# Two readings out of PSUM per bank, and the column sums of h on VectorE, in an eight-core graph attention kernel

### What is the reference?

```python
xp = jnp.einsum('bnd,do->bno', x, W_proj)
xh = xp.reshape(B, N, H, k).transpose(0, 2, 1, 3)
a_src = jnp.einsum('bhnk,hk->bhn', xh, W_att[:, :k])
a_dst = jnp.einsum('bhnk,hk->bhn', xh, W_att[:, k:])
scores = a_src[:, :, :, None] + a_dst[:, :, None, :] + b_att[None, :, None, None]
scores = jax.nn.leaky_relu(scores, negative_slope=NEG_SLOPE)
scores = jnp.where(mask, scores, NEG_INF)
att = jax.nn.softmax(scores, axis=-1)
out = jax.nn.relu(jnp.einsum('bhij,bhjk->bhik', att, xh))
...
x = _layernorm(x + _L0_gnn_ref(...), axis=-1)
x = _layernorm(x + _L1_gnn_ref(...), axis=-1)
```

### What was edited?

The neg sum of a row is multiplied by one row factor, the ratio of the two old ones, and added to the pos sum, which is left without a factor: `read_far` multiplies the neg part of a bank out of PSUM, `read_near` adds the pos part out of PSUM to it and writes `total` (now in two buffers). The addition of the whole head (`total` from `sums`) goes. The constant bound moves from the combination to the denominator (`inv_bound`, one more small GpSimd instruction a unit), and layer 0's ReLU from the residual to the combination. The sum of h over the eight node tiles, 14 GpSimd additions a unit, becomes two `tensor_reduce` instructions on VectorE, at slots 27 and 35; the mean moves from slot 33 to 37 and most of the fill instructions to later slots.

```diff
+BANK_TILES = 3
...
+        args = sb("args", [P, 3, T, H], fp32)
+        pvq = [sb(f"pvq{q}", [P, 3, T, H], fp32) for q in range(B)]
...
+        inv_bound = [sb(f"inv_bound{q}", [P, 1], fp32) for q in range(B)]
...
-        sums = sb("sums", [P, T, 2, KD], fp32)
-        total = sb("total", [P, T, KD], fp32)
+        far = [sb(f"far{k}", [P, BANK_TILES, KD], fp32) for k in range(2)]
+        total = [sb(f"total{k}", [P, T, KD], fp32) for k in range(2)]
...
-        SUM_AT = [[-1] + [3 * t for t in range(1, T)], [36 + 3 * t for t in range(T)], *([s + 3 for s in HIGH_AT[n]] for n in (2, 3))]
+        SUM_LOW, SUM_HIGH = 27, 35
...
-        MEAN = 33
-        FILL = [36, 37, 38, 39, 41, 43, 57, 58]
+        MEAN = 37
+        FILL = [41, 43, 44, 45, 46, 47, 57, 58]
...
+                nc.gpsimd.tensor_scalar(inv_bound[q][:, :], scale[q][:, :], 1.0 / TOP, None, ALU.mult).then_inc(bounds, 1)
...
-            def sum_tile(u, t):
-
-                q = graph(u)
-                if t == 0:
-                    return
-                pool.wait_ge(low_copied, T * u + t + 1)
-                pool.wait_ge(high_copied, T * u + t + 1)
-                if t == 1:
-                    wait(pool, mean_ps, u)
-                else:
-                    pool.wait_ge(summed, (T - 1) * u + t - 1)
-                total = h_sum[:, :].rearrange("p (h o) -> p h o", h=H)
-                first = h_ones[q][:, 0, :, 0:K] if t == 1 else total
-                for heads in (slice(0, HEADS_HALF), slice(HEADS_HALF, H)):
-                    both = nc.gpsimd.tensor_tensor(total[:, heads], first[:, heads], h_ones[q][:, t, heads, 0:K], ALU.add)
-                both.then_inc(summed, 1)
...
-                    for it in range(T):
-                        if unit_job(SUM_AT, u, T * h + it) is not None:
-                            sum_tile(*unit_job(SUM_AT, u, T * h + it))
...
-                nc.vector.tensor_tensor(args[:, 2], d, top, ALU.subtract)
+                nc.vector.tensor_tensor(args[:, 1], d, top, ALU.subtract)
                 nc.vector.tensor_tensor(zt[:, :, :], s, top, ALU.add).then_inc(guard, 1)
                 dve.wait_ge(guard, G_ARGS * u + G_ZT)
-                nc.vector.tensor_scalar(args[:, 0], zt[:, :, :], 1.0 - SLOPE, 0.0, ALU.mult, ALU.min)
-                nc.vector.tensor_scalar(args[:, 1], zt[:, :, :], SLOPE - 1.0, 0.0, ALU.mult, ALU.min)
-                nc.vector.tensor_scalar(args[:, 3], args[:, 2], SLOPE, None, ALU.mult).then_inc(guard, 1)
+                nc.vector.tensor_scalar(args[:, 0], zt[:, :, :], SLOPE - 1.0, 0.0, ALU.mult, ALU.min)
+                nc.vector.tensor_scalar(args[:, 2], args[:, 1], SLOPE, None, ALU.mult).then_inc(guard, 1)
...
-            def read_acc(G, it):
+            def read_far(G, it):
 
                 n, a, b = acc_group(G, it)
                 if it != b - 1:
                     return
                 u, h = divmod(G, H)
                 dve.wait_ge(attended, T * G + b)
-                factor = uvpq[graph(u)][:, 0:2, a:b, h:h + 1].rearrange("p k t a -> p t k a")
-                nc.vector.tensor_tensor(sums[:, a:b],
-                                        acc[n % ACCS][:, 0:(b - a) * W2].rearrange("p (t k c) -> p t k c", k=2, c=KD),
-                                        factor.to_broadcast([P, b - a, 2, KD]), ALU.mult).then_inc(acc_read, 1)
+                wait(dve, acc_read, n - 1)
+                factor = pvq[graph(u)][:, 0, a:b, h:h + 1].to_broadcast([P, b - a, KD])
+                parts = acc[n % ACCS][:, 0:(b - a) * W2].rearrange("p (t k c) -> p t k c", k=2, c=KD)
+                nc.vector.tensor_tensor(far[n % 2][:, 0:b - a, :], parts[:, :, 1, :], factor, ALU.mult).then_inc(far_read, 1)
+
+            def read_near(G, it):
+
+                n, a, b = acc_group(G, it)
+                if it != b - 1:
+                    return
+                dve.wait_ge(far_read, n + 1)
+                parts = acc[n % ACCS][:, 0:(b - a) * W2].rearrange("p (t k c) -> p t k c", k=2, c=KD)
+                nc.vector.tensor_tensor(total[G % 2][:, a:b, :], parts[:, :, 0, :], far[n % 2][:, 0:b - a, :], ALU.add)\
+                  .then_inc(acc_read, 1)
 
             def weights(G, tiles, step):
 
                 u, h = divmod(G, H)
-                q, s = graph(u), sums
-                ct = tiles.stop - tiles.start
+                q = graph(u)
                 dve.wait_ge(acc_read, acc_group(G, tiles.stop - 1)[0] + 1)
-                nc.vector.tensor_tensor(total[:, tiles, :], s[:, tiles, 0, :], s[:, tiles, 1, :], ALU.add)\
-                  .then_inc(dens, 1)
+                dve.wait_ge(bounds, BOUNDS * (u + 1))
+                nc.vector.tensor_scalar(den[:, tiles, :], total[G % 2][:, tiles, K:KD], inv_bound[q][:, 0:1], TINY,
+                                        ALU.mult, ALU.max).then_inc(dens, 1)
                 dve.wait_ge(dens, step + 1)
-                nc.vector.tensor_scalar(den[:, tiles, :], total[:, tiles, K:KD], TINY, None, ALU.max).then_inc(dens, 1)
-                dve.wait_ge(dens, step + 2)
                 nc.vector.reciprocal(inv[:, tiles, :], den[:, tiles, :]).then_inc(dens, 1)
                 if h == 0:
...
             def combine(G, tiles, step):
 
-                q = graph(G // H)
                 ct = tiles.stop - tiles.start
-                dve.wait_ge(dens, step + 3)
-                nc.vector.scalar_tensor_tensor(o[:, tiles, :], total[:, tiles, 0:K], bound[q][:, 0:1],
-                                               inv[:, tiles, :].to_broadcast([P, ct, K]), ALU.mult, ALU.mult)\
-                  .then_inc(combined, 1)
+                weight_of = inv[:, tiles, :].to_broadcast([P, ct, K])
+                dve.wait_ge(dens, step + 2)
+                if layer(G // H) == 0:
+                    nc.vector.scalar_tensor_tensor(o[:, tiles, :], total[G % 2][:, tiles, 0:K], 0.0, weight_of,
+                                                   ALU.max, ALU.mult).then_inc(combined, 1)
+                else:
+                    nc.vector.tensor_tensor(o[:, tiles, :], total[G % 2][:, tiles, 0:K], weight_of, ALU.mult)\
+                      .then_inc(combined, 1)
...
-                if layer(u) == 0:
-                    nc.vector.scalar_tensor_tensor(x_h, o_h, 0.0, x_h, ALU.max, ALU.add).then_inc(residual, 1)
-                else:
-                    nc.vector.tensor_tensor(x_h, o_h, x_h, ALU.add).then_inc(residual, 1)
+                nc.vector.tensor_tensor(x_h, o_h, x_h, ALU.add).then_inc(residual, 1)
...
+            def sum_heads(u, half):
+
+                q = graph(u)
+                heads = slice(half * HEADS_HALF, (half + 1) * HEADS_HALF)
+                copied = high_copied if half else low_copied
+                dve.wait_ge(copied, T * (u + 1))
+                wait(dve, mean_ps, u)
+                nc.vector.tensor_reduce(h_sum[:, half * HALF:(half + 1) * HALF].rearrange("p (h o) -> p h o", h=HEADS_HALF),
+                                        h_ones[q][:, :, heads, 0:K].rearrange("p t h o -> p h o t"), AX.X, ALU.add)\
+                  .then_inc(summed, 1)
...
-                        read_acc(G, it)
+                        read_far(G, it)
                         if norm is not None:
                             norm_aggregate(u - 1, norm)
                         if ahead and it in EDGES_AT:
                             pos_edges(G + 1, EDGES_AT[it])
+                        read_near(G, it)
                         if G > 0 and it == (LAST_RESIDUAL_AT if last else RESIDUAL_AT):
-                            combine(G - 1, slice(0, T), 3 * (G - 1))
+                            combine(G - 1, slice(0, T), 2 * (G - 1))
                             add_residual(G - 1)
+                        if s in (SUM_LOW, SUM_HIGH):
+                            sum_heads(u, int(s == SUM_HIGH))
...
-                pe.wait_ge(summed, (T - 1) * (u + 1))
+                pe.wait_ge(summed, 2 * (u + 1))
                 nc.tensor.matmul(wide[:, :], ones[:, :], h_sum[:, :], start=True, stop=True).then_inc(mean_ps, 1)
```

More of the change, by code:

```diff
@@ L67 @@
 G_A, G_B, G_TOP, G_ZT, G_ARGS = 1, 3, 4, 5, 6
+BOUNDS = 5
 assert H * K == D and UNITS == 4
@@ L111, in gat_two_layers @@
         zt = sb("zt", [P, T, H], fp32)
-        args = sb("args", [P, 4, T, H], fp32)
-        uvpq = [sb(f"uvpq{q}", [P, 4, T, H], fp32) for q in range(B)]
+        args = sb("args", [P, 3, T, H], fp32)
+        pvq = [sb(f"pvq{q}", [P, 3, T, H], fp32) for q in range(B)]
         x_tops = sb("x_tops", [P, PAIRS], fp32)
@@ L227, in gat_two_layers @@
         lo_q = sem("lo_q")
+        far_read = sem("far_read")
         acc_read = sem("acc_read")
@@ L353, in bound_h @@
                 q, l = graph(u), layer(u)
-                step = 4 * u
+                step = BOUNDS * u
                 pool.wait_ge(guard, G_ARGS * u + G_TOP)
@@ L368, in bound_h @@
                   .then_inc(bounds, 1)
```

(17 more changed lines are left out.)

### What does the profiler show before the change?

One profiled execution on the slowest core, in us unless ns is written; L12 is line 12 of the kernel. 1 busy time (PEld: TensorE's weight loads), 2 busy tenths in 40 slices (PEclk: granted clock), 3 DMA queues, 4 the chain that ended last, 5 costly groups with the idle time before them and its releaser, 6 DMA issues.

```text
span 546.7 us, 20019 instructions; the slowest of 8 cores (539.5 to 546.7 us)
## 1 busy us (share of the span) xinstructions
PE 469.7 (86%) x8982; PEld 425.2 (78%) x8982; DVE 438.2 (80%) x764; ACT 367.1 (67%) x496; POOL 269.4 (49%) x337
## 2 busy tenths in 40 slices
PE   2896898999998959799998998899989997878770
PEld 2785796887987959698987987798979886868770
DVE  0237569754888579998897999897998999999995
ACT  3235565574655398799883778799865877988604
POOL 0006449333176153866342895755426959674313
PEclk9998688888886669899998999799999997988895
DMA  7999011202005000000000000000000002110003
GB/s 221 303 309 318 34 42 40 79 2 78 2 9 149 2 3 2 2 3 4 2 3 3 2 3 2 2 2 2 3 3 2 2 4 79 41 41 2 3 4 153
DMA packets 11157, 26.84 MB, mean 49 GB/s; under 512 B 1216, under 2 KB 3392, under 8 KB 10944
## 3 DMA queue, kind: packets, MB, share of 16 engines
q1 hardware_dynamic: 9968, 24.45, 13.9%
q10 hardware_dynamic: 1104, 1.12, 0.7%
HBM read 21.37 MB, written 4.19 MB: 47 GB/s over the span
## 4 chain that ended last, share of the span: by engine, by line
DVE 42%; PE 36%; ACT 8%; issue 6%; POOL 4%; DMA 3%; ACTq 0%; POOLq 0%
PE acc L960 15%; DVE neg L724 9%; PE wide L996 8%; DVE pos L731 7%; ACT neg L472 5%; PE misc L983 5%; DVE sums L747 4%; DVE o L772 4%; DMA weight<-in_W 3%; DVE xs L803 3%; DVE total L757 3%; DVE y_parts L737 2%; POOL y L392 2%; DVE xs L786 2%; PE acc L996 1%
## 5 line engine op out<-in xcount | busy, mean ns | idle before, releaser
L472 ACT ACTIVATE neg<-s_ps,sd 128x1024 fp8e4<-128x1024 f32 x253 | 267.2, 1121 | 58.8 <-PE s_ps L933 58.8
L960 PE MATMUL acc<-y_parts,pos 128*128 128x65 f16 x4096 | 186.4, 199 | 26.1 <-DVE pos L731 21.1
L960 PEld LDWEIGHTS acc<-y_parts,pos 128*128 128x128 fp8e4 x4096 | 165.4, 102 | 46.7 <-DVE pos L731 23.5
L960 PE MATMUL acc<-y_parts,neg 128*128 128x65 f16 x4096 | 182.5, 199 | 0.0
L960 PEld LDWEIGHTS acc<-y_parts,neg 128*128 128x128 fp8e4 x4096 | 157.4, 101 | 0.0
L392 POOL TENSOR_TENSOR y<-h_ones,uvpq 128x260 f32<-128x260 f32 x128 | 119.3, 956 | 76.0 <-DVE y_parts L737 55.7
L724 DVE SCALAR_TENSOR_TENSOR neg<-neg,mask 128x512 int32<-128x512 int32 x128 | 95.9, 749 | 24.1 <-ACT neg L472 23.4
L731 DVE TENSOR_TENSOR pos<-neg,mask 128x512 int32<-128x512 int32 x128 | 110.0, 859 | 2.9
L400 POOL TENSOR_TENSOR y_parts<-y,y_parts 128x260 f16<-128x260 f32 x64 | 56.7, 906 | 74.5 <-ACT y_parts L480 74.5
L747 DVE TENSOR_TENSOR sums<-acc,uvpq 128x390 f32<-128x390 f32 (+1 forms) x97 | 49.0, 505 | 35.7 <-PE acc L960 35.4
L429 POOL TENSOR_TENSOR h_sum<-h_sum,h_ones 128x256 f32<-128x256 f32 x48 | 46.1, 980 | 2.2 <-POOL h_sum L429 2.0
(11 more groups left out here) (116 smaller groups left out, 447.8 us busy)
## 6 DMA issues: line engine op xcount, KB each, us to landing
adj_rows<-in_adjT SPq DMA_DIRECT2D x16, 512.0 KB, 9.4
xs<-in_x SPq DMA_DIRECT2D x8, 512.0 KB, 9.3
out_x<-xs SPq DMA_DIRECT2D x8, 512.0 KB, 2.8
xT<-in_xT SPq DMA_DIRECT2D x4, 512.0 KB, 12.6
xs<-in_xT SPq DMA_DIRECT2D x4, 512.0 KB, 16.2
weight<-in_W SPq DMA_DIRECT2D x3, 512.0 KB, 18.8
adj_rows<-in_W1T SPq DMA_DIRECT2D x1, 1024.0 KB, 6.8
neg<-in_W0T SPq DMA_DIRECT2D x1, 512.0 KB, 6.1
```

The source lines that it names most:

```text
L472: nc.scalar.activation(neg[G % 2][:, t, :], s_ps[:, :], ACT.Sign, bias=sd[graph(u)][:, t, H + h:H + h + 1], saturate=False).then_inc(signe ...
L960: last = nc.tensor.matmul(acc[bank % ACCS][:, at:at + KD], edge[:, t, cols], y_parts[G % 2][:, k, t, part], start=(t == 0 and part == 0), ...
```

### How fast was the old version?

| what | value |
|---|---|
| time, median of 3 runs | 547.21 us (543.12 to 547.60) |
| span of the profiled execution, its slowest core (core 1) | 546.7 us |
| spans of the 8 cores in it | 539.5 to 546.7 us |
| TensorE matmul, busy | 469.7 us (86%) |
| VectorE, busy | 438.2 us (80%) |
| ScalarE, busy | 367.1 us (67%) |
| GpSimd, busy | 269.4 us (49%) |
| 60 to 192 us: TensorE, VectorE, GpSimd busy; granted clock | 126.25, 96.33, 61.88 of 132 us; 0.77 |
| 192 to 322 us: the same | 116.38, 115.19, 73.40 of 130 us; 0.93 |
| 322 to 452 us: the same | 122.03, 118.95, 77.54 of 130 us; 0.97 |
| 452 to 546 us: the same | 63.95, 85.36, 46.82 of 94 us; 0.84 |

### Faster or slower?

New time over old: 1.0216, so slower.

The changed kernel takes 555.8 us (median of 4 runs, 555.58 to 556.5), the kernel before in the same comparison 545.3 us (543.12 to 547.6). The ratio is 1.0216 with a 95% interval of 1.0168 to 1.0264, so it is slower by about 2%, or 10.5 us.

A forecast was written before the change was run, and what follows sets the result against it. TensorE was taken to bound the first unit and VectorE the next two; heads -1.6 us, reductions +18.4 and 9 us given back net VectorE about +7 us, of which +2.5 us reaches the chain: 549.5 us, range 541 to 558 us.

The forecast's parts named there:

- VectorE's own work: Second and third units: VectorE busy 115 and 119 of 130 us and 42% of the chain, so its work decides.
- By the same rate 2.3 us: Sum of h on VectorE: each reduction reads 2048 elements a partition at 1.05 ns, 2.3 us; eight take 18.4 us.
- About a third: Units after the first: of 13.8 us of reductions, less some 5 us given back, a third reaches the chain, +2.5 us.
- The heads come out even: Readings per head: 776 ns addition removed, +0.43 us for split banks, +0.3 for dependences; about -0.05 us x 32, -1.6 us.
- Relief from GpSimd: GpSimd loses 46.1 us of sums, so VectorE's edge instructions beside it shorten; 9 us come back, partly in the first unit.
- The first unit hides its 4.6 us: First unit, 60 to 192 us: TensorE bounds it and VectorE has 36 us to spare, so 4.6 us of reductions cost nothing.
- The strongest way to the other side: VectorE's gaps swallow the reductions wholly and shorter edge instructions release TensorE earlier: about 541 us; faster by over 1% 0.24.

### Why was the prediction right and where it was wrong?

The main cause of the loss is the sum of h on VectorE, in two reductions of 3.85 us a unit whose elements lie 2080 bytes apart. Put alone into the kernel before they made it 557.4 us, against 544.75 us; taken out of the changed kernel they left 539.0 us, against 555.8 us; and with the same reductions reading adjacent elements, at 2.28 us each, the changed kernel took 539.8 us. TensorE waits behind a reduction in two ways: for the edge instructions that come after it in VectorE's program (2.05 us at 257 us), and with the matmul of the mean for the second reduction itself (5.8 us in four times). Behind the gap at 257 us its granted clock was 0.58 over 4 us.

The forecast was 549.5 us, 2.3 us above the 547.2 us before, in a range of 541 to 558 us; a change within 1% was held likeliest, at 0.44, and the loss of over 1% that came had 0.32. The time of 555.8 us lies in the range, and VectorE's own work did decide, but that the time fell into the range is in part luck: with reductions of the length that was forecast the kernel took 539.8 us, below the range. The dearer reductions, worth 16 us, covered terms that were forecast too high.

- **"By the same rate 2.3 us" for a reduction: mis-sized.** The rate of 1.05 ns per element came from readings of PSUM that take adjacent elements. The reduction took eight elements 2080 bytes apart and lasted 3.85 us, 1.8 ns per element after 0.14 us for the instruction. With adjacent elements it lasted 2.28 us, as forecast, with elements 8 bytes apart also 2.28 us, and with 16 bytes 3.82 us. The eight cost 30.8 us instead of 18.4, and this term alone moved the kernel by 16 us (555.8 against 539.8 us), more than the 12.6 us of instructions it shortened. The Trainium skill, in "Advanced Engine Details and Errata", section "SBUF Cachelines", says that SBUF has lines of 16 bytes and that at least two accesses must hit one line for full speed; by that rule 8 bytes are free and 16 are not, and the runs agree.
- **"About a third" of VectorE's added work lands on the chain: not one share.** The changed kernel without any sum of h is 16.8 us faster, against 30.8 us of reductions, or 55%. On the slowest cores of the profiles of these two kernels the three later units differ by 5.7, 1.7 and 7.9 us for 7.7 us of work each: two thirds, and all of it in the last. With adjacent elements they differ from the kernel without a sum by 1.2, -1.6 and 4.2 us for 4.6 us of work each: nothing in the two middle units together, and again nearly all in the last. So short reductions disappeared in the middle units and long ones did not. VectorE's larger gaps in the changed kernel stand before the first readings, where it waits for TensorE (39.2 us), and before `neg`, where it waits for ScalarE (24.3 us); before the reductions it was never idle. The clock took part: behind the 2 us gap at 257 us a projection that took 1.93 us in the kernel before took 3.25 us. How much of the loss is the clock's was not separated.
- **"The heads come out even": wrong, they gained.** The readings were well sized: 0.71 us for the two halves of a large bank (forecast 0.70) and 0.58 for a small one (0.55). But the forecast charged 0.3 us a head for three new dependences, and forgot that the removed addition had one of its own. VectorE was idle only 3.0 us in all before the 97 second readings, 0.03 us each. With the readings alone the kernel took 541.1 us against 544.75 us (ratio 0.9919, interval 0.9865 to 0.9972), with 10.3 us less of busy time on VectorE, 0.3 us a head instead of 0.05. Which of the dependences, the shorter residual or the earlier free bank brings the time was not separated.
- **Relief from GpSimd: there, and larger than forecast.** Nine us were forecast to come back to VectorE, of which little was to reach the time. With the sum on GpSimd VectorE was busy 427.9 us, with no sum anywhere 413.3 us, 14.6 us less, of which 10.1 us are the two edge groups (207.0 against 196.9 us). The time fell by 541.1 - 539.0 = 2.1 us, which the runs don't set apart from nothing; but this is the time of held cores. On cores that were not held (mean granted clock of 0.93 or more) the median span fell from 532.1 to 522.8 us, by 9 us. Mean and fill slots differ between these two kernels as well, and their part was not separated.
- **"The first unit hides its 4.6 us": half true.** The changed kernel is not later at the end of the first unit (211.4 us against 214.2, by the start of head 7's residual), but without a sum of h it is there at 207.9 us: of 7.7 us of reductions 3.5 were lost even here, and with adjacent elements 0.3 (208.2 us). The second held core of each of these three profiles has 210.6, 207.0 and 208.7 us.

So the parts are: about -4 us from the readings, about -2 us from GpSimd's relief, +17 us from the reductions as they read. The strongest way to the other side, that gaps swallow the reductions wholly, with 541 us, did not happen. With cheap reductions the time was 539.8 us, 0.8 us over the kernel without a sum, but on cores that were not held the difference was 6 us, and the last unit lost 4.2 of 4.6 us.

### What carries over to other kernels?

Before an addition along the far axis of a tile is priced, look at the distance between elements that are read one after the other: at 16 bytes and more, this reduction in fp32 cost 1.7 times the adjacent one, which a rate from other instructions does not tell. Work moved off an idle engine onto the one that bounds the kernel is not paid from its idle share: the same slots took up 2.28 us in the middle units and not 3.85 us, and the last unit took up neither. Look for what waits behind the slot. Here the mean's matmul waited for the second reduction in every unit; a later slot for it was not tried. And where cores of one program run at different granted clocks, compare cores at the same clock, or a loss of 10 us can look like a gain.

### What did the runs show of the hardware?

**The step between 8 and 16 bytes.** The same TENSOR_REDUCE of 2048 elements lasted 2278, 2278, 3816 and 3849 ns at distances of 4, 8, 16 and 2080 bytes. Between these four distances there is one step, from 8 to 16 bytes, and the further way to 2080 bytes adds 1%.

**The held clock of the first unit.** One stretch, 60 to 192 us, in the changed kernel on core 0 and on core 6 (busy us by engine, granted clock, DMA share, GB/s):

```profile
60.00:192.00 132.00, 116.99 (x2313) 106.74 (x2312) 104.74 (x190) 90.31 (x125) 45.17 (x57) 0.94 0.13 42
```

```profile
60.00:192.00 132.00, 126.44 (x2202) 113.77 (x2201) 95.11 (x174) 80.39 (x115) 40.59 (x51) 0.78 0.14 42
```

Core 0 came through with a mean granted clock of 0.94 and core 6 with 0.78, at the same program. From 62 to 169 us core 6 had 0.81 throughout, in every stretch of 10 us. That is a level of its own and no mixture of 1.2 and 2.4 GHz: the matmuls of one projection (ns, shortest, median and longest, 62 to 169 us) took nearly all the same time, core 6 first and then core 0:

```profile
L1002 PE MATMUL wide<-weight,xs x64: 451/453/568, 79.8 to 151.1; 128*128 128x272 f32 x64
```

```profile
L1002 PE MATMUL wide<-weight,xs x64: 392/392/497, 77.5 to 143.4; 128*128 128x272 f32 x64
```

It is not a level of the whole die: from 62 to 150 us cores 6 and 7 had 0.81 and cores 4 and 5, of the same die, 1.00.

The held core starts the residual of head 7 at 211.4 us, the other at 200.1 us. In the profile of before all eight cores were held; by a mean clock below 0.9 two, four, four and four were in the four runs of the changed kernel. The change is not what lets a core escape: in 19 later runs of the kernel before, only 48 of 152 cores had a mean of 0.88 to 0.905, the others 0.925 or more. What does stays open.
